# Projection, attention and feed of a layer as one program per engine, on a fixed map of SBUF

**Profiler page.** How to read it: one execution, slowest core, us unless ns; L and a number is a source line. 1 busy time by engine, 2 the same in 40 slices (tenths; PEclk the granted TensorE clock), 3 DMA queues, 4 the chain that set the end, 5 groups by cost and what they waited for, 6 DMA issues and landing times. The chain is left out here.

```text
span 3168.2 us, 105574 instructions
## 1 busy us (share of the span) xinstructions
PE 2955.8 (93%) x41356; PEld 2157.6 (68%) x41388; DVE 2607.4 (82%) x5505; ACT 1687.3 (53%) x3301; POOL 1076.7 (34%) x1434
## 2 busy tenths in 40 slices
PE   7989999999999799999997993999999969999999
PEld 4545777777777377777774552777777747777776
DVE  5759999999999499999985994777777669999997
ACT  4654888778887433333333661665665623333333
POOL 3551211212211122222223662555555612222222
PEclk9998999999999899999998996999999979999999
DMA  6664444444443222222223666455555322222221
GB/s 205 219 204 88 94 103 101 102 99 94 94 103 74 73 85 87 83 88 86 84 68 107 202 199 157 119 138 138 139 140 139 99 84 88 83 88 86 83 88 51
DMA packets 362150, 353.35 MB, mean 112 GB/s; under 512 B 79066, under 2 KB 298714, under 8 KB 361642
## 3 DMA queue, kind: packets, MB, share of 16 engines
q1 hardware_dynamic: 356003, 345.15, 39.6%
q10 hardware_dynamic: 5767, 2.68, 0.4%
HBM read 210.85 MB, written 135.27 MB: 109 GB/s over the span
## 5 line engine op out<-in xcount | busy, mean ns | idle before, releaser
L891 DVE TENSOR_REDUCE aA_nmax<-bank 128x1 f32<-128x512 f32 (+3 forms) x1216 | 715.0, 655 | 62.9 <-PE bank L952 56.8
L934 ACT ACTIVATE aA_prob<-bank 128x512 f32<-128x512 f32 (+1 forms) x1216 | 616.3, 581 | 196.2 <-PE bank L952 191.4
L952 PE MATMUL bank<-aA_ks,aA_qs 96*32 96x512 bf16 (+15 forms) x6144 | 512.5, 320 | 16.6 <-DMA aA_ks<-parts_A 12.7
L952 PE MATMUL bank<-aA_qs,aA_ks 99*32 99x512 bf16 (+11 forms) x6144 | 471.4, 314 | 7.0 <-ACT aA_prob L934 3.6
L875 POOL TENSOR_SCALAR_AFFINE_SELECT aA_prob<-aA_prob 128x512 f32<-128x512 f32 x256 | 160.9, 634 | 662.7 <-ACT aA_prob L934 662.7
L952 PE MATMUL bank<-aA_prob,aA_vq 128*32 128x512 f32 (+3 forms) x3072 | 356.1, 489 | 0.9 <-POOL aA_prob L875 0.9
L952 PEld LDWEIGHTS bank<-aA_ks,aA_qs 96*32 96x32 bf16 x6144 | 246.4, 96 | 125.6 <-DVE aA_nmax L891 45.2
L1382 ACT ACTIVATE aB_prob<-bank 128x512 f32<-128x512 f32 (+1 forms) x512 | 262.2, 574 | 88.1 <-PE bank L1421 84.4
L952 PEld LDWEIGHTS bank<-aA_qs,aA_ks 99*32 99x32 bf16 x6144 | 225.3, 96 | 62.6 <-ACT aA_prob L934 20.3
L1288 DVE TENSOR_REDUCE aB_nnear<-bank 128x3 f32<-128x480 f32 (+1 forms) x352 | 208.1, 636 | 57.0 <-PE bank L1421 52.1
L952 PE MATMUL bank<-mask_sb,ident_b 128*32 128x128 bf16 (+3 forms) x4096 | 237.8, 203 | 0.6 <-issue 0.5
(11 more groups left out here) (235 smaller groups left out, 6597.7 us busy)
## 6 DMA issues: line engine op xcount, KB each, us to landing
parts_A<-pA_part SPq DMA_DIRECT2D x96, 256.0 KB, 4.6
aA_qs<-parts_A SPq DMA_DIRECT2D x192, 128.0 KB, 4.0
parts_B<-pB_part SPq DMA_DIRECT2D x96, 256.0 KB, 2.6
aB_qs<-parts_B SPq DMA_DIRECT2D x192, 128.0 KB, 3.2
aA_ks<-parts_A SPq DMA_DIRECT2D x186, 128.0 KB, 4.0
aB_ks<-parts_B SPq DMA_DIRECT2D x186, 128.0 KB, 3.3
o_A<-aA_o_sb SPq DMA_DIRECT2D x32, 512.0 KB, 3.0
o_B<-aB_o_sb SPq DMA_DIRECT2D x32, 512.0 KB, 2.9
```

The costliest lines, as they stand in the source:

```text
L891: nc.vector.tensor_reduce(dst, src, AX.X, ALU.max, negate=True).then_inc(s["m_taken"], 1)
L934: nc.scalar.activation(dst, src, ACT.Exp, scale=SCALE).then_inc(s["e_taken"], 1)
L952: return nc.tensor.matmul(out, lhsT, rhs, start=start, stop=True, skip_group_check=True)
```

**Timings so far.**

| what | value |
|---|---|
| median of 3 runs | 3175.98 us (3173.67 to 3176.52) |
| the profiled execution's own time | 3170.18 us |
| its span | 3168.2 us |
| PE busy | 2955.8 us (93%) |
| DVE busy | 2607.4 us (82%) |
| ACT busy | 1687.3 us (53%) |
| POOL busy | 1076.7 us (34%) |
| PE busy in 40 slices, tenths | 7989999999999799999997993999999969999999 |
| granted PE clock in 40 slices, tenths | 9998999999999899999998996999999979999999 |

**Reference program.**

```python
def _layernorm(x, axis=-1, eps=1e-05):
    m = jnp.mean(x, axis=axis, keepdims=True)
    v = jnp.var(x, axis=axis, keepdims=True)
    return (x - m) / jnp.sqrt(v + eps)

def _L0_attn_a_ref(x, W_qkv, b_qkv, W_o, b_o):          # dense causal, 16 heads of 16
    qkv = (x @ W_qkv.T + b_qkv).reshape(b, t, 3, N_HEADS, D_HEAD)
    Q, K, V = jnp.moveaxis(qkv, 2, 0)                   # then (b, h, t, d)
    scores = jnp.einsum('bhqd,bhkd->bhqk', Q, K) / np.sqrt(D_HEAD)
    attn = jax.nn.softmax(scores + causal, axis=-1)
    O = jnp.einsum('bhqk,bhkd->bhqd', attn, V)
    return O.transpose(0, 2, 1, 3).reshape(b, t, d) @ W_o.T + b_o

def _rope_apply(x, cos_h, sin_h):
    xe, xo = x[..., 0::2], x[..., 1::2]
    re = xe * cos_h - xo * sin_h
    ro = xe * sin_h + xo * cos_h
    return jnp.stack([re, ro], axis=-1).reshape(x.shape)

def _L0_attn_b_ref(x, W_qkv, W_out, b_out):             # causal and sparse, with rotation
    q, k, v = ...                                       # x @ W_qkv, 16 heads of 16
    q, k = _rope_apply(q, cos_h, sin_h), _rope_apply(k, cos_h, sin_h)
    scores = jnp.einsum('bhtd,bhkd->bhtk', q, k) / jnp.sqrt(jnp.float32(dh))
    local_ok = (rel <= 0) & (rel >= -127)
    allowed = (local_ok | (k_idx % 64 == 0) | (q_idx % 64 == 0)) & (rel <= 0)
    w = jax.nn.softmax(jnp.where(allowed, scores, -1e9), axis=-1)
    return jnp.einsum('bhtk,bhkd->bhtd', w, v) ... @ W_out + b_out

def _L0_ffn_ref(x, w_gate, w_up, w_down):               # 256 -> 704 -> 256, fp4 values per block of 16
    gate, y = fp4_linear(x, w_gate), fp4_linear(x, w_up)
    return fp4_linear(jax.nn.silu(gate) * y, w_down)

x = x + _L0_attn_a_ref(_layernorm(x), ...)              # x: (8, 1024, 256) float32
x = x + _L0_ffn_ref(_layernorm(x), ...)
x = x + _L0_attn_b_ref(_layernorm(x), ...)
x = x + _L0_ffn_ref(_layernorm(x), ...)
```

**Change tried.**

- All three stages of a layer are now written as functions of the engines, and one block per layer runs them one after the other in each engine's stream. Where one block ended and the next began, there are now waits on single semaphores. The two layers are still apart: the semaphores are cleared between them.
- SBUF buffers get fixed offsets (class Room), so that the buffers of one stage lie clear of those of the next that are filled early, or wait for their last use.
- The loads of q and k of attention's groups 0, 1 and 2 are issued by SP among the stores of the projection's units 13, 14 and 15.
- The feed's first loads wait for the stored reciprocals of the sums of batches 0 to 6 and for the end of group 29's products. The last group's result is stored from within the feed's loads.
- The turning of the feed's weights in A moves from the end of the projection to just before attention's first exponential.
- Rotation in B: four DVE products of 512 columns per pair of chunks become two of 1024, with a table of cos, sin, cos. One of the two DVE additions per unit moves to GpSimd.
- Feed: the bias matmul goes, and GpSimd adds the bias to the tile of x that DVE adds later.

The diff, cut to its core and with changes of indentation alone left out:

```diff
+class Room:
...
+    def take(self, name, shape, dt=F32, n=2):
+        size = math.prod(shape[1:]) * (2 if dt == BF16 else 4)
+        made = []
+        for i in range(n):
+            space = next(x for x in self.free if x[1] - x[0] >= size)
+            made.append(self.nc.alloc_sbuf_tensor_at(f"{self.name}_{name}{i}", shape, dt, offset=space[0]))
+            space[0] += -(-size // 32) * 32
+        return made
...
+class Stage:
...
+    def __init__(self, sync, gpsimd, vector, scalar, tensor, early=None, last=None):
+        self.sync, self.gpsimd, self.vector, self.scalar, self.tensor = sync, gpsimd, vector, scalar, tensor
+        self.early, self.last = early, last
...
 # project_stage
-        with nc.Block() as block:
-            @block.sync
-            def _(sp):
+    def sync(sp, early):
         if rope:
...
             if (k := at(STORE)):
+                early(sp, k.t)
...
-        if extra:
-            extra.wait_later(sp)
-        for q in range(2):
-            sp.wait_ge(v_stored[q], 16 * (NU // 2))
-            for j in range(3):
-                sp.wait_ge(part_stored[j][q], 32 * (NU // 2))
...
+        def last_odd(m):
+            pool.wait_ge(s["prod_ready"], m.t * 4 + 4)
+            need(pool, s["rest_ready"], (m.t - 2) * NCH + 4)
+            nc.gpsimd.tensor_tensor(turned[m.p][:, 3, :], prod[:, 1, 2, :], prod[:, 1, 3, :],
+                                    ALU.add).then_inc(s["last_odd_ready"], 1)
...
             need(dve, s["even_ready"], (m.t - 1) * 2 + i + 1)
-            need(dve, s["odd_ready"], (m.t - 1) * 2 + i + 1)
-            cos, sin = (tab[:, w, m.p * W:(m.p + 1) * W] for w in range(2))
-            nc.vector.tensor_tensor(prod[:, i, 0, :], ps_qk[:, 2 * i, :], cos, ALU.mult)
-            nc.vector.tensor_tensor(prod[:, i, 1, :], ps_qk[:, 2 * i + 1, :], sin,
-                                    ALU.mult).then_inc(s["prod_ready"], 1)
-            nc.vector.tensor_tensor(prod[:, i, 2, :], ps_qk[:, 2 * i, :], sin, ALU.mult)
-            nc.vector.tensor_tensor(prod[:, i, 3, :], ps_qk[:, 2 * i + 1, :], cos,
+            need(dve, s[("odd_ready", "last_odd_ready")[i]], m.t)
+            src = ps_qk[:, 2 * i:2 * i + 2, :]
+            for j in range(2):
+                nc.vector.tensor_tensor(prod[:, i, 2 * j:2 * j + 2, :], src,
+                                        tab[:, j:j + 2, m.p * W:(m.p + 1) * W],
                                     ALU.mult).then_inc(s["prod_ready"], 1)
...
             if m:
                 products(m, 1)
-                odd(m, 1)
...
 # attend_stage (attend_sparse_stage alike)
+def parts_there(eng, done, b):
+    for part in done["parts"]:
+        for sem in part:
+            eng.wait_ge(sem, (b + 1) * 32)
...
+def all_stored(eng, done):
+    parts_there(eng, done, BATCH - 1)
+    v_there(eng, done, BATCH - 1)
+    eng.wait_ge(done["part2_ready"], UNITS * 4)
...
-        def load_qk(n):
+    def load_qk(sp, n):
             b, g = n // NG, n % NG
+        if g == 0:
+            parts_there(sp, done, b)
...
+    def early(sp, unit):
+        n = unit - 13
+        if n >= 0:
+            if n == 2:
+                sp.wait_ge(done["xn_ready"], UNITS)
+                sp.wait_ge(done["xT_turned"], UNITS)
+            load_qk(sp, n)
+    def sync(sp):
+        sp.wait_ge(weights.quantised["d"], 1)
         for n in range(2):
-            load_v(n)
-        load_rows(0)
-        load_qk(3)
+            load_v(sp, n)
+        load_rows(sp, 0)
+        sp.wait_ge(done["v_done"], UNITS)
+        load_qk(sp, 3)
         for n in range(NQ):
             if n + 1 < NQ:
-                load_rows(n + 1)
+                load_rows(sp, n + 1)
+                store_o(sp, n)
             else:
-                invert_sums()
-            store_o(n)
+                invert_sums(sp)
             if n + RING < NQ:
-                load_qk(n + RING)
+                load_qk(sp, n + RING)
             if n + 2 < NQ:
-                load_v(n + 2)
-        sp.wait_ge(s["rden_stored"], 16 * (BATCH - 1))
+                load_v(sp, n + 2)
+    def last(sp):
+        store_o(sp, NQ - 1)
...
-        for r in range(NP6):
-            act.dma_start(ks[0][r:KROWS:NP6, :, :], parts_v[K_PART[r], NG, 0]).then_inc(qk_loaded[0], 16)
+        weights.copy_turned(act, TURN_BANKS)
+        all_stored(act, done)
...
             if n == 0 and i == 0:
+                pe.wait_ge(done["rest_ready"], UNITS * 4)
+                weights.turn(pe, TURN_BANKS)
+                pe.wait_ge(weights.copied, len(weights.turns))
...
 # feed_stage
-            @block.sync
-            def _(sp):
+    def room_free(eng):
-        sp.dma_start(den[:, :], sums_of(o_dram, BATCH - 1)).then_inc(s["den_loaded"], 16)
+        eng.wait_ge(core.sem("a_pv_done"), (NQ - 2) * groups_pv)
+    def sync(sp, last):
+        room_free(sp)
+        sp.wait_ge(core.sem("a_rden_stored"), 16 * (BATCH - 1))
         def step(at):
             if (k := at(LOAD)):
-                if isinstance(k.t, int) and k.t == 3:
+                if isinstance(k.t, int) and k.t == 2:
+                    last(sp)
+                    sp.dma_start(den[:, :], sums_of(o_dram, BATCH - 1)).then_inc(s["den_loaded"], 16)
+                if isinstance(k.t, int) and k.t == 7:
                     sp.wait_ge(s["rden_ready"], 1)
                     sp.dma_start(by_tile(rden_dram, BATCH - 1), den[:, :]).then_inc(s["rden_stored"], 16)
-                if isinstance(k.t, int) and k.t == 7:
+                if isinstance(k.t, int) and k.t == 9:
                     sp.wait_ge(s["rden_stored"], 16)
                 need(sp, s["on_ready"], k.t - 1)
...
+            if (k := at(NORM_O)):
+                pool.wait_ge(x_loaded[k.p], (k.half + 1) * 16)
+                nc.gpsimd.tensor_tensor(xin[k.p][:, :], xin[k.p][:, :], bo_sb[:, :],
+                                        ALU.add).then_inc(s["xb_ready"], 1)
...
                 dve.wait_ge(s["proj_done"], j.t + 1)
-                dve.wait_ge(x_loaded[j.p], (j.half + 1) * 16)
+                dve.wait_ge(s["xb_ready"], j.t + 1)
                 need(dve, x1_stored[j.p], j.half * 16)
...
-                nc.tensor.matmul(ps_y, pick[0:96, :], brow[0:96, :], start=True, stop=False)
                 for c in range(DC):
-                    ins = nc.tensor.matmul(ps_y, onT[k.p][:, c, :], wo_sb[:, c, :], start=False,
+                    ins = nc.tensor.matmul(ps_y, onT[k.p][:, c, :], wo_sb[:, c, :], start=(c == 0),
                                            stop=(c == DC - 1))
...
+        pe.wait_ge(core.sem("a_m_taken"), bank_uses["m"])
+        pe.wait_ge(core.sem("a_e_taken"), bank_uses["e"])
...
 # build, for each layer
+            with nc.Block() as block:
+                @block.sync
+                def _(sp):
+                    project.sync(sp, attend.early)
+                    attend.sync(sp)
+                    feed.sync(sp, attend.last)
...
-    rope = np.concatenate([np.cos(ang).T[pair], np.sin(ang).T[pair]], axis=1).astype(np.float32)
+    cos, sin = np.cos(ang).T[pair], np.sin(ang).T[pair]
+    rope = np.concatenate([cos, sin, cos], axis=1).astype(np.float32)
```

More of the change, by code:

```diff
@@ new lines, in project_stage @@
+    sb = room.take
+    room.goto(B_PROJ)
+    xin, xn = sb("xin", [P, A4, D]), sb("xn", [P, A4, D])
+    xT = sb("xT", [P, DC, A4, P])
+    if rope:
+        tab = sb("tab", [P, 3, T], n=1)[0]
+        prod = sb("prod", [P, 2, 4, W], n=1)[0]
+        turned = sb("turned", [P, NCH, W])
+    else:
+        room.goto(A_PROB)
+    part = [sb(f"part{j}_", [P, NCH, W], BF16) for j in range(3)]
+    rest = sb("rest", [P, NCH, W])
+    vs = sb("vs", [P, NG, A4, HQ * DH])
+    if not rope:
+        room.goto(64 * KB - 512 + 6 * KB)
@@ new lines, in attend_sparse_stage @@
+                        masks, own, kfix_dram, qfix_dram, gfix_dram, room):
+    sb = room.take
+    qk = sb("qk", [P, 2, HQ, T], BF16, RING)
+    qs, ks = ([x[:, i, :, :] for x in qk] for i in range(2))
+    vs = sb("vs", [P, QT, HQ, DH], n=V_RING)
+    prob = sb("prob", [P, HQ, 2 * P], n=QT)
+    pfar = sb("pfar", [P, T])
+    pg = sb("pg", [P, T], n=1)[0]
+    pgT = sb("pgT", [P, QT, HQ, NGLOB], n=1)[0]
+    o_sb = sb("o_sb", [P, T])
+    den = sb("den", [P, BATCH - 1, P], n=1)[0]
+    room.goto(B_FREE + 512)
@@ new lines, in attend_sparse_stage, with bank_of, after, bank_clear @@
+    v_loaded, m_loaded = core.sems(f"{name[0]}_v_loaded", V_RING), core.sems(f"{name[0]}_m_loaded")
+    o_stored = core.sems(f"{name[0]}_o_stored")
+    ps_m = [bank[:, i, :] for i in range(SPARSE_BANKS["m"])]
+    ps_e = [bank[:, len(ps_m) + i, :] for i in range(SPARSE_BANKS["e"])]
+    ps_o = bank[:, 6:8, :]
+    def bank_of(line, *unit):
+        return (ps_e if line == "e" else ps_m)[SEQ[line][unit] % SPARSE_BANKS[line]]
+    def after(line, *unit):
+        return SEQ[line][unit] + 1
+    def bank_clear(line, *unit):
+        return SEQ[line][unit] + 1 - SPARSE_BANKS[line]
@@ new lines, in load_qk @@
+    def load_qk(sp, n):
```

(66 more changed lines are left out.)

2274 lines of the change are left out of this document (1101 added, 1173 removed).

**Effect.** The kernel now needs 1.2% less time.

The changed kernel takes 3137.52 us (median of 4 runs, 3135.1 to 3139.2), the kernel before 3174.82 us (4 runs, 3172.22 to 3176.52). The ratio is 0.9883, with a 95% interval of [0.9866, 0.99]. It is faster, clear of the noise, by 37 us of the 77 that were forecast, and it ends above the range of 3072 to 3130 us. The gain is 1.2%; by a threshold of 2% the two kernels would count as the same, to which the forecast gave a chance of 0.03.

What follows compares the result with a forecast made beforehand. TensorE was taken to bound the steady stretches, and only the order of work the stage ends. Terms of 12 + 7 + 4 + 33 + 7 + 14 = 77 us gave 3099 us, range 3072 to 3130.

Steps and rivals of the forecast that it cites:

- The largest term: Between projection and attention in B: with three groups loaded, even running at about 1943 us instead of 1976, 33 us sooner.
- The 12 us of project A to attend A: Between projection and attention in A: TensorE idles from about 223 to 236 us; group 0 already loaded gives 12 us.
- The 7 us of attend to feed in A and 4 in B: Attention to feed: first loads need only stored reciprocals, no barrier, 7 us in A; reciprocals come later in B, 4 us.
- The 14 us of the bias matmul: Both feeds: dropping the bias matmul frees TensorE's path of 0.11 us in each of 128 tiles, 14 us.
- The rival: Feeds: GpSimd's 128 additions stretch DVE to 9.8 us per tile, 96 us longer, ending at 3209 us; chance of slower 0.03.
- The 7 us of project B: Projection in B: moved addition and wide products relieve DVE, gaining about half a microsecond per unit, 7 us in 16 units.
- the half microsecond: Projection in B, gain per unit: DVE's 13 us falls by some 1.8, but TensorE needs about 12.

**Why the prediction was right in direction and wrong in size.**

The forecast was 3099 us (3072 to 3130), 77 us faster; the kernel took 3137.52 us against 3174.82, 37 us faster (ratio 0.9883, 95% interval 0.9866 to 0.99). By the spans of the two traces the gain is 32.3 us.

**The main cause of the shortfall.** The largest term said that with three groups loaded ahead, attention B would run evenly 33 us sooner after the projection's end. It gained nothing: from the start of the last projection matmuls to the first general exponential (of the queries that are not global) it was 71.1 us before and 71.8 us after. That step failed: it took the loads of q and k for the thing waited for, and asked neither when the projection's stores land nor what stands ahead of them in the queue. The change put each group's 14 or 15 issues, 9 to 10 us of SyncE's one queue in order, ahead of the stores of units 13, 14 and 15, and all loads of v behind all stores. The last unit's parts (the pieces of q and k that the projection stores) lay ready at about 1894.7 us and their stores went out from 1909.81 to 1917.9. ScalarE's first exponential, of the global queries, waited 32.2 us for them, until 1925.56 us, and GpSimd's copy of v 30.1 us for the loads behind them, until 1926.85 us. The parts themselves were some 5 us late, as ScalarE stood 7.0 us for the v store of unit 13 behind the first group's loads.

The runs show that the order of this queue is the cause of 14 us of the shortfall, and that its two waits had to be mended together. With each unit's stores ahead of that unit's loads, but v still last, the kernel was no faster than the change (ratio 0.9902 against 0.9883), and with the last stores issued by ScalarE neither (0.9882). With v of the first group ahead, but the stores still late, it was 0.9885. With stores and v both ahead, and group 1's loads behind them, it was 0.9867, as the new order made a third wait, of 26.6 us: TensorE waited for a small constant that now stood behind group 1's loads (0.7 us in the change itself). With that constant also early, the only difference from the last, the kernel took 3124.1 us against 3175.2, ratio 0.9839 (0.982 to 0.9859), and the hole was 56.5 us. That is 14 us better than the change (0.0044 of 3175), of the 40 that are missing. Without any early loads in B the ratio was 0.9916, so the loads themselves were worth some 10 us even where they stood, though the two intervals just overlap.

**What stays open.** By the forecast the hole would be 38 us (71.1 less 33), and the best order that was run has 56.5. In it, group 1's loads were issued from 1900.8 to 1909.3 us, its first maxima came at 1914.9, and the granted clock was 0.50 from 1900 to 1930 us. The DMA engines were busy for 77% of 1877 to 1927 us at 197 GB/s, and the parts stored by the last units have to be written and read back in that time. Whether DMA throughput, the half clock or the depth of the chain sets the rest was not settled. A v store took 3.5 us to land before the change and 8.0 in it; with ScalarE issuing the last unit's stores beside SyncE's loads, 12.0. So a part of the wait is traffic, but no run took bytes away. Nor was it tried to move group 1's loads to another queue.

**The 12 us of project A to attend A** came as 8.0. The maxima on DVE did start 20.4 us sooner, at 215.78 instead of 236.15. The first exponential came only 10.3 us sooner, at 257.37. What the step missed was the turning of the feed's weights. Before, it ran from 215 to 223 us in the projection's tail, with a granted clock of 0.99 to 1.00; now it stands between the maxima and the exponentials. The timeline of TensorE and of DVE of the kernel after:

```profile
246.59 2.90 PE L290 MATMUL bank<-ident,pA_w_g 88*128 88x88 f32 x16
249.55 2.87 PE L290 MATMUL bank<-ident,pA_w_u 88*128 88x88 f32 x16
252.48 3.67 PE L290 MATMUL bank<-ident,pA_w_d 128*128 128x128 f32 x12
```
```profile
258.15 0.69 DVE L948 TENSOR_REDUCE aA_nmax<-bank 128x1 f32<-128x512 f32 x1 [10.47 <-PE bank L1008]
```

DVE stood 10.47 us behind it, at a granted clock of 0.50. That this piece costs 10 us is read from the trace; no run moved it away. By the end of attention A the gain was 8.0 us, but the same program of layer A ended that stage anywhere from 1053.14 to 1059.85 us in the other kernels, so this term is known to some 3 us only.

**The 7 us of attend to feed in A and 4 in B** were really there at the first tile: in A it started 15.5 us sooner, 7.5 more than the end of attention; in B 30.8, where attention's first general exponential had come 24.8 sooner. Most of it was given back by the seventh tile (9.5 and 25.7 us sooner), because the store of attention's last result and a load that waits for it now stand between the loads of the second and the third tile. The third tile came 7.1 us after the second instead of 2.9. With that store two tiles later it came after 3.1 us, and the kernel's ratio was 0.9871 against 0.9883. From the first tile to the seventh, feed A took 41.8 us before, 47.7 in the change and 44.0 with this edit, feed B 43.3, 48.4 and 43.4. The gain of 4 us in the time is of the size of the intervals, so the timelines show the place, and the time shows its price less firmly.

**The 14 us of the bias matmul** held: 0.113 us per tile on TensorE's path, 9.180 to 9.067 us, in both feeds. The rival did not come, that GpSimd's additions would stretch DVE until it bounds the tile at 9.8 us. (Its price of 96 us is reckoned from a tile of 9.05 us, which is nearer the tile after; from the 9.18 us before it would be 79.) The additions did stretch: 1434 ns each, and one small instruction of DVE went from 169 to 700 ns. But DVE worked 8.39 us of a tile's 9.18 before (365.45 of 400) and works 8.55 of 9.07 after (377.13 of 400), so it took up 0.16 of the 0.8 us that it had to spare. By the events at the stages' ends 11 of the 14 us arrived, as about 2.2 us were lost between feed A's last tiles and project B.

**The 7 us of project B** were too few: 11.5 us. TensorE's wait for the projection's next input fell from 14.2 us to 2.2 in the stage. The forecast took TensorE's need for about 12 us per unit and its waits for small, and called the half microsecond a guess. But the first units ran at 11.2 us in both kernels, so TensorE needs no more than that; the later ones went from 12.92 to 11.75 us. Together the terms outside the hole brought 33.0 us of the 44 that were forecast for them; project B's surplus of 4.5 us, on a guess, is luck, and it hides part of what the others lack.

**What to carry to other kernels.**

An early load is not free where it shares a queue with stores: each issue took 0.6 us, and the 14 of one group held back the 7 stores that the next stage really waited for. Before counting on an overlap, list everything that the first instructions of the next stage wait for (here the landing of the last stores, v, and a constant of a few rows), and what the stage before waits for too (its buffers come free when its stores land), and order the queue by when each is needed; where several waits end at the same time, mending one shows nothing. When work leaves a stage's tail, look where it stands afterwards: the weight turning had been hidden and was then exposed for 10 us.

**What the runs showed of the hardware.**

**GpSimd and DVE hold each other up on certain pairs of instructions.** The timelines of GpSimd and of DVE at the same moment of feed A, after:

```profile
1298.61 1.43 POOL L1776 TENSOR_TENSOR fA_xin<-fA_xin,bo_sbA 128x256 f32<-128x256 f32 x1
```
```profile
1298.58 0.87 DVE L1805 SCALAR_TENSOR_TENSOR fA_qh_v<-fA_h,fA_qh_rinv 128x704 f32<-128x704 f32 x1
1299.37 0.70 DVE L1795 TENSOR_SCALAR fA_qx_s<-fA_qx_amax 128x16 f32<-128x16 f32 x1
```

GpSimd's addition takes 0.72 us where DVE leaves it alone (at 1057.14 us). Here it begins just after a DVE instruction with two inputs in SBUF. It ends at 1300.04 us, 0.6 us after that one has ended, and the next instruction of DVE, which takes 169 ns elsewhere, ends at 1300.07. So the addition seems to wait for the first and to hold up the second. The Trainium skill states this pattern (page "SBUF — State Buffer", section "Who interferes with whom"): an instruction of DVE with two SBUF inputs contends with a GpSimd instruction that reads SBUF, a tensor_scalar may do so too, and the later one blocks for all of the other's length. This trace agrees, with 1.43 and 0.70 us; no run took either side away.

**How long a DMA takes to land depends on what is in flight.** A v store of 512 KB landed 3.5 us after its issue before the change, at 1915.53 us. In the change the last one, issued at 1917.28 us, took 8.0, with 277 GB/s flowing from 1915 to 1920 us. With the last unit's stores issued by ScalarE while SyncE issued group 2's loads, it took 12.0. GpSimd's copy of v came 9.0 to 9.5 us after the last of its loads in the three kernels where loads of q and k stood right ahead of them in SyncE's queue, and 1.9 to 3.9 us after it in the change and the four others where stores stood there. The Trainium skill (page "DMA: Bandwidth & Descriptors", section "Anatomy of one DMA — SWDGE (gpsimd) path") gives about 2 us as the fixed part of one DMA that GpSimd issues. The stores here were issued by SyncE and ScalarE and took 3.5 to 12.0 us in all, so in such a stretch the traces have to be asked.

**Issuing stores from a second engine gave less than it promised.** ScalarE issued the last v store 18.8 us sooner than SyncE did in the change (1898.48 and 1917.28), and it landed 14.8 us sooner; the kernel's time was the same (ratio 0.9882 against 0.9883).
